# Feed-forward of the last pair of a local stack: one PSUM bank, or the banks that attention has left

### What is the reference?

```python
def _layer(x, wqkv, qs, ksc, wo, lg, lb, w1, b1, w2, b2):
    ...                                   # local attention, windows of 64, 8 heads
    x = x + o @ wo
    h = shift_token(x)
    mu = h.mean(-1, keepdims=True)
    var = h.var(-1, keepdims=True)
    h = (h - mu) / jnp.sqrt(var + 1e-05) * lg + lb
    h = h @ w1 + b1                       # 128 -> 2 x 341
    a, g = jnp.split(h, 2, axis=-1)
    h = a * jax.nn.gelu(g, approximate=False)
    x = x + h @ w2 + b2                   # 341 -> 128
    return x
...
x = x + attn_a(layernorm(x))
x = x + ffn(layernorm(x))                 # stack l: two layers
x = x + attn_b(layernorm(x))
x = x + ffn(layernorm(x))                 # stack m: two layers
```

### What does the change do?

For the last pair only, the three widenings of the GELU half go to SC, SC + 1 and QK, those of the gated half to QK + 1, ONE and FF, and the two outputs to PV and SC. The waits of TensorE for GELU and gate between the widenings, and for the update between the two outputs, are left out for that pair; the gate waits for its GELU itself.

```diff
+        def wide_bank(m, part, c):
+
+            if m < LAST - 1:
+                return FF
+            return (QK + 1, ONE, FF)[c] if part == 0 else (SC, SC + 1, QK)[c]
+
+        narrow_bank = lambda m, at: FF if m < LAST - 1 else (PV, SC)[at]
+
...
                     if part == 1:
                         pe.wait_ge(s["hn"], m + 1)
-                        if c >= 1:
+                        if c >= 1 and m < LAST - 1:
                             pe.wait_ge(s["gelu"], HIDT * m + c)
+                    elif m == LAST - 1:
+                        pe.wait_ge(s["hn"], m + 1)
                     elif c == 0:
                         pe.wait_ge(s["gelu"], HIDT * (m + 1))
                     else:
                         pe.wait_ge(s["gated"], HIDT * m + c)
                     lo, k = HID * part + P * c, CHUNKS[c]
-                    pe.matmul(ps[0:k, FF, :], w.w1_l[:, layer(2 * m), lo:lo + k], hn[:], start=True, stop=True).then_inc(s["wide"], 1)
+                    pe.matmul(ps[0:k, wide_bank(m, part, c), :], w.w1_l[:, layer(2 * m), lo:lo + k], hn[:], start=True, stop=True).then_inc(s["wide"], 1)
...
                     if at == 0:
                         pe.wait_ge(s["gated"], HIDT * (m + 1))
-                    else:
+                    elif m < LAST - 1:
                         pe.wait_ge(s["y_new"], j)
...
-                            ins = pe.matmul(ps[:, FF, 0:T], w.w2_l[0:k, layer(j), c, :], gT[0:k, c, at, 1:T + 1],
+                            ins = pe.matmul(ps[:, narrow_bank(m, at), 0:T], w.w2_l[0:k, layer(j), c, :], gT[0:k, c, at, 1:T + 1],
...
-                    nc.scalar.activation(gel[0:k, c, :], ps[0:k, FF, :], ACT.Gelu,
+                    nc.scalar.activation(gel[0:k, c, :], ps[0:k, wide_bank(m, 1, c), :], ACT.Gelu,
...
                     dve.wait_ge(s["wide"], 2 * HIDT * m + HIDT + c + 1)
+                    if m == LAST - 1:
+                        dve.wait_ge(s["gelu"], HIDT * m + c + 1)
...
-                    nc.vector.scalar_tensor_tensor(out=gT[0:k, c, :, 1:T + 1], in0=ps[0:k, FF, :].rearrange("p (b k) -> p b k", b=2),
+                    nc.vector.scalar_tensor_tensor(out=gT[0:k, c, :, 1:T + 1], in0=ps[0:k, wide_bank(m, 0, c), :].rearrange("p (b k) -> p b k", b=2),
...
-                        ins = nc.vector.tensor_tensor(yfin[rows, at, :], ps[rows, FF, 0:T], yb[rows, at, half:T + half], ALU.add)
+                        ins = nc.vector.tensor_tensor(yfin[rows, at, :], ps[rows, narrow_bank(m, at), 0:T], yb[rows, at, half:T + half], ALU.add)
```

### Where does the old version spend its time?

How to read it: one execution, slowest core, us unless ns; L and a number is a source line. 1 busy time by engine, 2 the same in 40 slices (tenths; PEclk the granted TensorE clock), 3 DMA queues, 4 the chain that set the end, 5 groups by cost and what they waited for, 6 DMA issues and landing times. The chain is left out here.

```text
span 2622.1 us, 51737 instructions
## 1 busy us (share of the span) xinstructions
PE 2314.3 (88%) x18488; PEld 1342.7 (51%) x18488; DVE 1867.9 (71%) x4383; ACT 1548.5 (59%) x3769; POOL 1301.6 (50%) x1090
## 2 busy tenths in 40 slices
PE   2999988999879789999769999799998797899996
PEld 1566655656533245565436666455655332455653
DVE  6777767888744568888547777688886355788873
ACT  2666655666637446766426667467665463566662
POOL 0565646666610047666326566466664000666661
PEclk9999999999989899999979999999999898999997
DMA  3000000000000000000000000000000000000000
GB/s 118 1 1 1 1 1 1 2 1 2 1 1 1 1 1 1 2 1 10 17 10 1 1 1 1 1 2 1 2 1 1 1 1 1 1 2 1 2 9 25
DMA packets 17849, 15.31 MB, mean 6 GB/s; under 512 B 3322, under 2 KB 15796, under 8 KB 17588
## 3 DMA queue, kind: packets, MB, share of 16 engines
q1 hardware_dynamic: 17588, 11.92, 1.5%
HBM read 9.82 MB, written 2.10 MB: 5 GB/s over the span
## 5 line engine op out<-in xcount | busy, mean ns | idle before, releaser
L873 POOL TENSOR_TENSOR a_pr<-a_ex,a_inv 128x512 f32<-128x512 f32 x256 | 260.9, 1040 | 97.7 <-DVE a_inv L787 97.6
L691 ACT ACTIVATE a_ex<-a_sc,a_neg_max 128x256 f32<-128x256 f32 x512 | 255.8, 502 | 39.9 <-DVE a_neg_max L776 38.6
L856 POOL TENSOR_TENSOR a_qk<-a_r 128x512 f32<-128x512 f32 x80 | 101.9, 1274 | 248.8 <-DVE a_r L753 248.8
L1564 POOL TENSOR_TENSOR l_pr<-l_pr,l_inv 128x512 f32<-128x512 f32 x128 | 132.2, 1040 | 145.0 <-DVE l_inv L1405 144.8
L1564 POOL TENSOR_TENSOR m_pr<-m_pr,m_inv 128x512 f32<-128x512 f32 x128 | 132.3, 1040 | 144.4 <-DVE m_inv L1405 144.2
L776 DVE CUSTOM_DVE_ANT_0 a_sc<-a_ps,bias_a 128x256 f32<-128x256 f32 x512 | 193.3, 415 | 0.0
L1532 POOL TENSOR_TENSOR l_qk<-l_r 128x1024 f32<-128x1024 f32 x64 | 150.7, 2355 | 72.3 <-PE l_ps L989 34.3
L1532 POOL TENSOR_TENSOR m_qk<-m_r 128x1024 f32<-128x1024 f32 x64 | 150.8, 2356 | 69.7 <-PE m_ps L989 34.3
L1827 ACT ACTIVATE b_hidden<-b_ps,b_b 128x1024 f32<-128x1024 f32 x128 | 139.2, 1111 | 57.7 <-PE b_ps L1701 57.0
L1268 ACT ACTIVATE l_pr<-l_ps,l_neg_max 128x128 f32<-128x128 f32 x512 | 144.1, 378 | 14.5 <-DVE l_neg_max L1396 14.0
L1268 ACT ACTIVATE m_pr<-m_ps,m_neg_max 128x128 f32<-128x128 f32 x512 | 144.1, 378 | 14.5 <-DVE m_neg_max L1396 14.0
(11 more groups left out here) (286 smaller groups left out, 5969.1 us busy)
## 6 DMA issues: line engine op xcount, KB each, us to landing
out<-x SPq DMA_DIRECT2D x8, 256.0 KB, 2.3
x<-in_x_and_one_part_more SPq DMA_DIRECT2D x8, 256.0 KB, 2.7
wqkv_l<-in_L_ffn_wqkv SPq DMA_DIRECT2D x1, 1536.0 KB, 7.4
w_l<-in_L_ffn_w SPq DMA_DIRECT2D x1, 682.0 KB, 9.6
wqkv_a<-in_L_attn_a_Wq SPq DMA_DIRECT2D x1, 512.0 KB, 4.4
wo_l<-in_L_ffn_wo SPq DMA_DIRECT2D x1, 512.0 KB, 8.4
wo_a<-in_L_attn_a_Wo SPq DMA_DIRECT2D x4, 128.0 KB, 2.8
setup_signed<-const_signed_a SPq DMA_DIRECT2D x1, 256.0 KB, 3.1
```

Source lines behind the costliest of these rows:

```text
L691: nc.scalar.activation(ex[:, i % 2, k, e, :], sc[:, i % 2, k, e, :], ACT.Exp, bias=neg_max[:, i % 2, k, e:e + 1], scale=-1.0, accum_out=to ...
L873: nc.gpsimd.tensor_tensor(pr[:, u % 4], ex[:, i % 2, k], inv[:, i % 2, k, :].unsqueeze(2).broadcast_to((P, 2, T)), ALU.mult).then_inc(s["p ...
L1564: nc.gpsimd.tensor_tensor(pr[:, n % 2, e], pr[:, n % 2, e], inv[:, n % 2, e, :].unsqueeze(2).broadcast_to((P, 4, P)), ALU.mult).then_inc(s ...
```

### What were the times without the change?

| | us |
|---|---|
| median of 3 runs (2621.22 to 2634.89) | 2624.8 |
| the profiled execution, its own time | 2623.83 |
| its span in the profile | 2622.1 |
| TensorE busy | 2314.3 (88%) |
| VectorE busy | 1867.9 (71%) |
| ScalarE busy | 1548.5 (59%) |
| GpSimd busy | 1301.6 (50%) |
| four transposes of the pair before (L1138), at the start of the drain of stack `l` of part 2 | 0.60 |
| one product for an output in the drain of stack `m` of part 2 (L1119, six matmuls) | 2.93 |

### Did it help?

New time over old: 0.9849, so faster.

The kernel with the change takes 2584.76 us (median of four runs, 2583.72 to 2587.18) against 2624.11 before (four runs too, 2621.22 to 2634.89). The ratio is 0.9849, 95% interval 0.9822 to 0.9876: faster by 1.5%, or 39.4 us.

What follows compares the result with a forecast made beforehand. The prediction took the four last-pair drains, with each step waiting for the one before, as the place of gain: 2 x (6.6 + 8) = 29 us, perhaps one more, giving 2595 us, 8 in 10 between 2582 and 2607.

Steps and rivals of the forecast that it cites:

- The place and the path: Only the four last-pair drains change; each step waits for the one before, the next stage for the residual; steady order unchanged.
- The widenings of stack `l`: First stack's drain, first widening to last gate's end: 11.6 us becomes 8.1 with six widenings in a row, 3.5 saved.
- the price of a widening in a row: In the first stack's drain, each of six widenings issued in a row was taken to cost 1.12 us.
- The two outputs: First stack's drain, last gate to last update: 7.3 us becomes some 4.1 without the wait between them, 3.1 saved.
- Stack `m`: Second stack's drain: 4.3 us saved if the clock stays down, 11.6 if busier TensorE keeps it up; 8 taken.
- The way to miss: All four drains still at half clock, next stage's opening colder, handing back most of some 17 us: about 2618 us.

### Why was the prediction right in direction and short in size?

The time, 2584.8 us, lies in the range of 2582 to 2607 but 10 us under the 2595 that were called likeliest.

**The main cause.** A drain is the stretch in which the last pair of a stack has the engines to itself, from the start of its first widening to the end of its addition to x. Giving the last pair's six widenings and two outputs banks of their own, without the waits between them, shortened each of the four drains to 11.9 us; before, they took between 20.8 and 26.0. Together that is 42.9 us. Two causes make up that sum. The new order, at the full clock, is worth 24.8 us (four times 18.11 less 11.92, where 18.11 us is a drain of the old order at that clock): 19.9 from the widenings, 4.9 from the outputs. The other 18.1 us are TensorE's clock, which in the profiled executions fell to half (from 2.4 to 1.2 GHz) in every drain before and stayed at full speed in every drain after. This was shown by itself: with the old order, all its waits and the one bank, but unread products put in TensorE's gaps, the drains fell from 90.6 to 73.8 us and the kernel from 2627.1 to 2608.6 us. The rows of the kernel before give the same share by another way: added up over the four drains, its matmuls on the path took 18.0 us longer than the same ones at the full clock (an output 2.93 us and not 1.57, the second widening of the last drain 2.04 and not 1.10, the closing transposes 1.12 and not 0.66).

**The place and the path: right.** The prediction said that the drains happen four times, that each step in them waits for the one before, and that the next block waits for their end. The 42.9 us that went from the drains appear as 40.0 us of span. The steady stages run the same instructions in the same order.

**The widenings of stack `l`, forecast 3.5 us, measured 5.0 in part 2.** The step that failed is the price of a widening in a row. It was taken as 1.12 us, the time of a widening that stands alone. In the burst, five of them took 4.46 us, 0.89 each, at a granted clock of 1.00 as well. From the start of the first widening to the burst, with the four transposes between, it took 1.40 us, not 1.72. To the end of the last gate the drain took 6.64 us and not 8.1. The Trainium skill, "TensorE: Matmul & The Clock Gate", section "Step-by-step: what each phase is for", says that the end of one matmul, while its last columns still pass through the array, overlaps the fill of the next. The trace agrees with it: 0.89 us in a row against 1.12 alone.

**The two outputs, forecast 3.1 us in stack `l`, measured 3.4 in part 2: the size nearly right, the reason only half named.** The prediction named the wait between the two. At the full clock that wait is worth 1.2 us. But it priced a product at 1.57 us, which is the full clock, where the kernel before had these rows:

```profile
2044.00 2.40 PE L1119 MATMUL l_ps<-l_gT,w_l 128*128 128x256 f32 x6 [0.84 <-DVE l_gT L1441]
...
2047.36 2.93 PE L1119 MATMUL l_ps<-l_gT,w_l 128*128 128x256 f32 x6 [0.97 <-DVE l_yfin L1459]
```

So some 2.2 of the 3.1 us were a clock that comes back, without a reason given for it. It did come back: the twelve matmuls took 2.86 us in one run. The closing transposes gained by it too, 0.46 us in each of the four drains. That the outputs brought so much although the wait between them is short was also seen with only the outputs on two banks and the widenings as before: the kernel took 2614.7 us, and the removed wait accounts for only 4.9 of the 11.0 us saved behind the last gates.

**Stack `m`, forecast 8 us each, with bounds of 4.3 and 11.6, measured 10.8 and 14.1.** The step that failed is the guess that the clock would come back only partway. It was at 1.00 through every drain of the profiled execution after, so the high end applied, and the price of widenings in a row put part 2 above it: in part 2 the stretch to the last gate went from 16.28 to 6.64 us, and what lies behind it from 9.69 to 5.28. In part 1, before the change, the clock fell only at the fifth widening (1.57 us; the sixth took 2.00), so less was to be gained there.

**The way to miss, a burst still clocked at half and a colder start of the next stage (2618 us): the first did not come about in the kernel after, the second only once.** With only the widenings on banks of their own, and the outputs as before, two drains began at half speed and two dipped in the burst, and the kernel still took only 2590.3 us. The first twelve matmuls of attention B, which follow the drain of stack `l`, took 8.44 us in part 1 (7.21 before) and 6.88 in part 2 (7.60 before).

The clock's two levels show in the rows as 1.10 and 2.04 us for the same widening (the second of a drain), at granted clocks of 1.00 and 0.50. The Trainium skill, "TensorE: Matmul & The Clock Gate", section "What's actually happening", says that the throttled state is the default and that activity releases it. The trace agrees: unread products in the gaps, and nothing else changed, brought the granted clock of the last drain from 0.53 to 1.00.

What is left are the 2.9 us that the span lost outside the drains. The stretch from the end of stack `l`'s drain to the first widening of stack `m`'s, the same instructions in all five kernels, took between 531.9 and 537.8 us in the ten passes traced, a spread larger than the 2.9. The spread lies in attention B, the first part of the stretch: up to the first product of stack `m` it took 156.4 to 162.3 us, at granted clocks from 0.90 down to 0.85, and the rest took 375.5 us in all ten. Before, the two passes of attention B took 156.4 and 160.8 us, after, 162.3 and 159.2: 4.3 more together, of which the other stretches gave 1.4 back. With only the outputs on two banks, 157.8 and 162.3 us stood in one and the same execution, so these traces don't tie the difference to the change. What moves the clock there stays open.

### What carries over to other kernels?

In a drain where every step waits for the last, look at the clock of the small products, not only at the waits: here 18 of the 43 us saved were matmuls at half speed, and putting the products into idle banks, so that they run in a burst, won both the waits and the clock. Price products that will run in a row by a row of them in the trace (0.89 us here), not by a lone one (1.12). In the traces the widenings alone saved 30.7 us of drain and the outputs alone 15.7, both together 42.9 and not 46.4. The difference is smaller than the 4.7 us by which the place of the clock's fall changed one drain between two traces, so whether such gains add up is not shown here.

### What did the runs show that was not expected?

The clock doesn't fall at a fixed place. The widenings of stack `m` in part 2, in the same order and with the same waits, took 16.28 us in the kernel before and 11.62 with only the outputs on two banks. The burst of ten matmuls of the later widenings took 4.46 us in the kernel after, and 6.14 with only the widenings on their own banks, in the same order up to there. Each profile shows one execution. The four times of the kernel after lie within 3.5 us of each other, the fifteen of the kernel before within 17.2 us; that this too is the clock is suggested, not shown, by the mean granted clock of those fifteen, 0.969 in the fastest and 0.960 in the slowest.
